# Attention heads on one core: where the score tile of five key blocks lies in its two PSUM banks

## The diff under test

In tile j = 4 the scores lie in the columns 128 to 767 of the PSUM tensor, where they lay in 0 to 639. The bank boundary at column 512 then splits the five key blocks into 384 and 256 columns. The other tiles lie as before. ScalarE's and DVE's reads follow; their destinations don't move.

```diff
+        def score_columns(j):
+
+            a = P if j == 4 else 0
+            return slice(a, a + (j + 1) * P)
...
-                    act.activation(g[:, j % 4, 0:(j + 1) * P], scores[j % 2][:, 0:(j + 1) * P],
+                    act.activation(g[:, j % 4, 0:(j + 1) * P], scores[j % 2][:, score_columns(j)],
                                    ACT.Sign).then_inc(sign_done, 1)
...
-                    dve.tensor_tensor_reduce(e[:, j % 4, 0:(j + 1) * P], scores[j % 2][:, 0:(j + 1) * P],
+                    dve.tensor_tensor_reduce(e[:, j % 4, 0:(j + 1) * P], scores[j % 2][:, score_columns(j)],
                                              g[:, j % 4, 0:(j + 1) * P], SCALE, 0.0, ALU.mult, ALU.max,
                                              top[:, w.batch, j:j + 1]
...
-                    for a in range(0, (j + 1) * P, CH):
-                        r = slice(a, min(a + CH, (j + 1) * P))
-                        last = split_products(pe, scores[j % 2][:, r],
+                    keys = score_columns(j)
+                    for a, b in ((keys.start, min(CH, keys.stop)), (CH, keys.stop)):
+                        if a >= b:
+                            continue
+                        r = slice(a - keys.start, b - keys.start)
+                        last = split_products(pe, scores[j % 2][:, a:b],
                                               [(q_hi, q_lo, qk_hi[:, w.batch, KMAT, r],
                                                 qk_lo[:, w.batch, KMAT, r])])
                     last.then_inc(scores_done, 1)
```

## The computation

```
xn = layernorm(x)
q, k, v = xn @ W_Q + b_Q, xn @ W_K + b_K, xn @ W_V + b_V      # by head
q, k = rotary(q), rotary(k)
scores = where(causal, q @ k.T / sqrt(128), 0)
m = max(|scores|) over keys;  s = sign(scores)
w = s * exp(s * scores - m)
z = (w / (sum |w| + 1e-6)) @ v
out = z @ W_O + b_O
```

## Where the time went without the edit

| what | value |
|---|---|
| time, median of 3 runs | 1289.47 us (1289.27 to 1294.31) |
| profiled execution, its own time | 1293.91 us |
| its span in the profile | 1292.1 us |
| TensorE matmul busy (PE) | 1198.6 us, 93% |
| DVE, ScalarE, GpSimd busy | 75%, 67%, 73% |
| one unit, 600.22 to 626.94 us: PE busy | 26.72 us of 26.72 us |
| the same: DVE, ScalarE, GpSimd busy | 23.49, 21.75, 25.38 us |

### Profiler output for the unedited kernel

The page is one execution under the profiler, slowest core; times in us unless marked ns, Lnnn a source line. Parts: engine busy times, 40 slices in busy tenths (PEclk is TensorE's granted clock), DMA queues, the critical chain, the costliest instruction groups (busy, mean ns, idle before and its releaser), DMA issues. The chain is left out here.

```text
span 1292.1 us, 20473 instructions
## 1 busy us (share of the span) xinstructions
PE 1198.6 (93%) x6274; PEld 957.6 (74%) x6274; DVE 962.9 (75%) x2164; ACT 861.8 (67%) x1748; POOL 940.0 (73%) x953
## 2 busy tenths in 40 slices
PE   2899999869999999999999999999999999856976
PEld 2688788657877878778777787777877787635876
DVE  4887312268888898888888888888888888477524
ACT  1778522248877888788887887878878788625411
POOL 1644322379989899999999999999999899516543
PEclk9999999879999999999999999999999999987788
DMA  6355300101101011010110101101011010020001
GB/s 172 131 164 178 131 1 1 29 1 50 30 21 34 17 51 33 17 33 18 50 33 17 38 13 50 34 17 49 2 50 34 17 38 18 1 102 1 1 17 49
DMA packets 62666, 56.32 MB, mean 44 GB/s; under 512 B 7392, under 2 KB 50784, under 8 KB 62560
## 3 DMA queue, kind: packets, MB, share of 16 engines
q1 hardware_dynamic: 61840, 52.75, 13.7%
q10 hardware_dynamic: 720, 2.27, 0.5%
HBM read 36.13 MB, written 18.87 MB: 43 GB/s over the span
## 5 line engine op out<-in xcount | busy, mean ns | idle before, releaser
L917 POOL TENSOR_TENSOR a_g<-a_g,a_e 128x128 f32<-128x128 f32 (+7 forms) x256 | 362.5, 1427 | 23.4 <-ACT a_e L808 23.4
L1138 PE MATMUL a_bank<-a_wt,a_v 128*128 128x512 f32 (+3 forms) x768 | 265.3, 488 | 1.9 <-ACT a_wt L846 1.0
L808 ACT ACTIVATE a_e<-a_e,a_nmax 128x128 f32<-128x128 f32 (+7 forms) x256 | 190.0, 767 | 74.0 <-DVE a_nmax L987 73.9
L1138 PEld LDWEIGHTS a_bank<-a_wt,a_v 128*128 128x128 f32 x768 | 140.9, 190 | 102.7 <-issue 79.8
L977 DVE CUSTOM_DVE_ANT_0 a_e<-a_scores,a_g 128x128 f32<-128x128 f32 (+7 forms) x256 | 190.4, 754 | 21.2 <-issue 15.0
L799 ACT ACTIVATE a_g<-a_scores 128x128 f32<-128x128 f32 (+7 forms) x256 | 163.7, 647 | 52.2 <-PE a_scores L79 23.2
L1006 DVE SCALAR_TENSOR_TENSOR a_rot_b<-a_bank,a_bias,a_sin 64x512 f32<-64x512 f32 x256 | 192.1, 750 | 3.7
L817 ACT ACTIVATE a_e<-a_g 128x128 f32<-128x128 f32 (+7 forms) x256 | 173.4, 678 | 11.3 <-POOL a_g L917 10.2
L1120 PE MATMUL a_bank<-ident,a_g 128*128 128x128 f32 x1152 | 169.5, 274 | 5.0 <-POOL a_g L917 1.7
L932 POOL TENSOR_TENSOR a_rot_a<-a_rot_a,a_rot_b 128x512 f32<-128x512 f32 x128 | 165.0, 1289 | 10.4 <-DVE a_rot_b L1006 10.2
L942 POOL TENSOR_TENSOR a_qk_lo<-a_rot_a,a_qk_hi 128x512 fp32r<-128x512 f32 x128 | 164.0, 1293 | 0.0
(11 more groups left out here) (208 smaller groups left out, 2627.6 us busy)
## 6 DMA issues: line engine op xcount, KB each, us to landing
v_scr<-f_v_out SPq DMA_DIRECT2D x64, 256.0 KB, 2.4
a_v<-v_scr SPq DMA_DIRECT2D x32, 512.0 KB, 4.2
a_raw<-in_w_qkv SPq DMA_DIRECT2D x16, 385.5 KB, 3.3
acc<-in_x SPq DMA_DIRECT2D x4, 512.0 KB, 8.6
f_raw_v<-in_w_qkv SPq DMA_DIRECT2D x16, 128.0 KB, 3.5
a_raw_o<-in_w_o SPq DMA_DIRECT2D x16, 128.0 KB, 2.0
out<-acc SPq DMA_DIRECT2D x8, 256.0 KB, 2.1
f_idx<-in_idx ACTq DMA_DIRECT2D x2, 688.0 KB, 9.6
```

Source lines behind the costliest of these rows:

```text
L808: act.activation(r, r, ACT.Exp, bias=nmax[:, w.batch, t:t + 1], scale=1.0).then_inc(exp_done, 1)
L917: pool.tensor_tensor(a, a, e[:, t % 4, 0:(t + 1) * P], ALU.mult).then_inc(mult_done, 1)
L1138: last = pe.matmul(bank[:, a:CH], v[:, w.batch, k, :], wt[c][:, k, a:CH], start=(k == 0), stop=(k == 4 * c + 3))
```

## Forecast, written ahead of the run

TensorE was taken to bound the heads stage. A saving of 0.09 us in each of 32 units, 2.9 us in all, was taken off the time before, giving 1286.5 us, with a range from 1283.5 to 1289.3.

## On the chip

The kernel needs nearly the same time, 0.3% less.

| what | before | after |
|---|---|---|
| time, median of 22 runs each | 1291.97 us (1288.52 to 1294.96) | 1286.91 us (1284.64 to 1291.42) |
| ratio after to before | | 0.997, 95% interval 0.996 to 0.998 |
| span of the profiled execution | 1292.1 us | 1286.7 us |
| its own time | 1293.91 us | 1288.46 us |

The kernel is faster by 0.3%, which is 0.003 x 1292 = 3.9 us, and by the interval 2.6 to 5.2 us. The two medians lie 5.1 us apart, but the times of both kernels scatter over 6 to 7 us, so the ratio is the better measure. The times of each kernel fall into a lower and an upper group: before, 9 runs of 1288.5 to 1289.7 us and 13 of 1291.6 to 1295.0; after, 12 of 1284.6 to 1287.0 and 10 of 1288.5 to 1291.4. Lower group against lower and upper against upper, the medians are 3.3 and 3.4 us apart.

The account below looks back on a forecast made before the run.

Parts of the forecast that it names:

- TensorE sets the pace in the heads stage, so its saving comes off one for one: Heads stage: TensorE busy 875.5 of 894 us, so time taken out of its queue shortens the kernel nearly one for one.
- Three products of 128 columns cost hardly less than three of 256: Tile of five key blocks: the three short products take 0.28 us; three of 256 columns should cost hardly more.
- 0.09 us saved in a unit, 2.9 us in all: Tile's six products: 1.06 us becomes 0.97, saving 0.09 us per head and batch, 2.9 us over 32 units.
- The order of the sizes does not matter for the sum: The 0.97 us came from 256 columns ahead of 384, the reverse order; the sum was claimed to be unaffected.
- The way to a slower end: Sign and reduction each take some 0.2 us longer, GpSimd delays TensorE: about 1293 us; slower by over 0.5%: chance 0.04.

## Looking back

### Why the prediction was right

What was predicted, and what the traces and runs showed:

- **TensorE sets the pace in the heads stage, so its saving comes off one for one: right.** Between 400 and 1000 us TensorE is busy for 600.00 of 600 us in the kernel before and in that after. From the first product of the changed tile to the next score tile TensorE needed 4.69 us before and 4.55 after, and the whole unit, one head of one batch, fell by nearly the same, from 26.72 to 26.58 or 26.59 us. The stretch from the first to the last unit's tile of two key blocks fell by 3.6 us, from 832.8 to 829.2. The whole kernel fell by 0.3% (interval 0.2 to 0.4%), 3.9 us.
- **Three products of 128 columns cost hardly less than three of 256: right, and it is the main cause.** The prediction read this off the distances between starts and gave no reason for it. With the three short products widened to 256 columns and nothing else changed, the unit still took 26.72 us. What the change gains is therefore in its other half, 384 columns for 512 in three products, which brought the unit to 26.59 us. The reason is the weight load: the loads of 128 weight columns beside the short products start 0.11 us apart, while 128 columns of scores stream in 0.06 us. In a kernel whose five other groups of 512 columns in a unit were split into 384 and 128, 64 weight columns and not 128 in the second and third product of each short group let the products follow after 0.06 us, and the unit fell from 27.37 to 26.80 us. Those two products also write half the rows of scores, which that run does not separate from the load; the starts in the load queue speak for the load. The Trainium skill, "TensorE: Matmul & The Clock Gate", section "LDWEIGHTS (loading the stationary operand)", gives the time of a weight load as its columns over 1.2, in ns, from which 107 ns for 128 columns and 53 ns for 64 follow as estimates. The traces agree for 128 columns, with 0.11 us. Loads of 64 columns started 0.05 to 0.06 us apart, which is also the pace of the products beside them, so they show only that such a load takes no longer. From the traces the break-even is estimated at about 256 columns, which stream in 0.12 us, and the same five groups split into 256 and 256 fit that, with 4 ns for each additional matmul.
- **0.09 us saved in a unit, 2.9 us in all: too small.** This is the term that was mis-sized. The sum compared the six products of the tile up to the start of the value product (attention weights times values) behind them, and there 1.06 us became 0.98. But behind a short product the first matmul of the value product was followed after 0.48 us, and behind a product of 256 columns after 0.43, so the value product took 3.49 us before and takes 3.43 after. The start of its weight load fits this: 0.06 us ahead of that first matmul before, and 0.13 us ahead after, where a load takes 0.11. The 0.05 us that was left out brings the saving of a unit to 0.13 to 0.14 us and 32 units to 32 x 0.135 = 4.3 us, of which the ratio shows 3.9. By the ratio the measured gain is still within the 2 to 4 us that the prediction allowed for, and the time of 1286.91 us lies 0.4 us from the 1286.5 predicted. That nearness is partly luck: the median of the kernel before was 1289.47 us in its first 3 runs and 1291.97 us in 22, and 2.9 us off the latter would have been 1289.1. A starting value that was 2.5 us too low made up for a saving that was too small.
- **The order of the sizes does not matter for the sum: nearly right.** The tile moved by 384 columns, with 128 columns ahead of 512, changed place and order together, and the unit took 26.68 to 26.69 us where it took 26.72. So place and order together are worth 0.03 to 0.04 us and the sizes 0.13. There the first long product, and not the value product, was the one that took longer.
- **The way to a slower end, in which the sign and the reduction suffer from a read of 384 and 256 columns from the two banks: did not happen.** ScalarE's sign took 685 ns before and after, and DVE's reduction 825 ns.

The strongest other explanation of the gain, that a tile in another place is better for somebody, was tested with the tile moved by 384 columns and the products at 128 and 512: 0.9992 of the time of before (0.9977 to 1.0007). That interval just reaches the change's own (0.996 to 0.998), so it is the unit that decides, with 26.68 to 26.69 us against 26.58 to 26.59 after the change.

### What to carry to other kernels

Where TensorE sets the pace and each matmul brings its own weights, price a matmul by the larger of its stream and of the next weight load, not by its columns alone: here, with 128 weight columns for each, 128 and 256 columns cost the same. Cut a row of work so that no piece streams for less time than a load takes (384 and 256 here, or 256 and 256 for 512, at 0.01 us for a group of three products), and avoid the short remainder that full banks leave over (512 and 128). In the sum, read up to the second instruction behind the changed place, because an uncovered load shows as a longer time of the one that follows.

### What the runs showed of the hardware that was not expected

- The least distance that the weight load sets between matmuls adds up when it is hit often: five groups of 512 columns cut into 384 and 128 made the kernel 1.5% slower than the kernel before, with 0.16 us for each group beyond the unit of the kernel after, while the cut into 256 and 256 cost 0.06 us for all five together.
- A matmul more, with its weight load, cost 4 ns as long as all pieces had 256 columns.
- Once TensorE alone sets the pace, the length of a unit repeats within 0.02 us in at least 27 of 31 distances, in each of the seven traces. So differences of 0.1% of a unit can be read from one trace, where the times of whole executions scatter over 0.5%.
